# A reordered step in the state-space part of a Mamba block with a routed feed-forward: merges first, residual sum first

## The diff under test

In TensorE's program the state products (`states`) go ahead of the second projection, both `levels` go ahead of the first `ys`, and the logits stand between the two `ys`. The first output half takes bank WD0 in place of WD1; the logits go to PM1, one of the banks of the level products, and so wait for both merges. On VectorE the residual sum `x1` goes ahead of the first convolution, the second `merge` goes ahead of the decay factors (`facs`), and both gates go ahead of the routing (`top`).

```diff
@@ -263,8 +263,8 @@
             return b.c < NB - 1, b.c < NB, b.c > 0
 
 
-        SLOT = {"xnt": 0, "out": 1, "xi0": 0, "xi1": 1, "z0": 0, "z1": 1, "ua": 0, "ub": 1, "x2t": 0, "lv": 1, "y0": 1, "lg": 0,
-                "y1": 1}
+        SLOT = {"xnt": 0, "out": 1, "xi0": 0, "xi1": 1, "z0": 0, "z1": 1, "ua": 0, "ub": 1, "x2t": 0, "lv": 1, "y0": 0, "y1": 1}
+        lgt = PM[1][:].rearrange("p a c t -> p (a c t)")[:, 0:C * NE]
         consts = [(ident, "ident"), (onesm, "onesm"), (tlv, "tlv"), (tend, "tend"), (msk, "msk"), (rowmask, "rowmask"),
                   (w_in, "w_in"), (conv_w, "conv_w"), (conv_b, "conv_b"), (w_bcd, "w_bcd"), (bdt, "bdt"), (alog, "alog"),
                   (dcol, "dcol"), (w_out, "w_out"), (gw, "gw"), (gb, "gb"), (sb2, "sb2"), (iota, "iota"), (idc, "idc"),
@@ -850,7 +850,7 @@
 
                 v.wait_ge(p_lg, m.at(1, 1))
                 wait(v, v_pos, m.at(1, 0))
-                link(v.tensor_tensor(LG[:], WD[SLOT["lg"]][:, 0:C * NE].rearrange("p (c e) -> p c e", e=NE),
+                link(v.tensor_tensor(LG[:], lgt.rearrange("p (c e) -> p c e", e=NE),
                                      gb[:].unsqueeze(1).broadcast_to([P, C, NE]), ALU.add))
                 step_over()
                 for t in range(C):
@@ -919,10 +919,11 @@
                     chain["loop"], chain["k"], chain["done"] = b, 0, 0
                 elif chain["loop"] is not None:
                     chain["done"], chain["loop"], chain["k"] = chain["base"] + NCH * b.c, None, 0
+                if route:
+                    x1(m, SLOT["out"])
                 if front:
                     conv(n, 0)
                 if route:
-                    x1(m, SLOT["out"])
                     ln2(m)
                 if front:
                     conv(n, 1)
@@ -940,20 +941,19 @@
                     tok_b(n)
                 if normal:
                     ln_apply(n.next())
+                if back:
+                    merge(b, 1)
                 if front:
                     facs(n)
                 if back:
                     gate(b, 0, SLOT["y0"])
-                    merge(b, 1)
-                if back:
                     gate_z(b, 0)
+                    gate(b, 1, SLOT["y1"])
+                    gate_z(b, 1)
                 if route:
                     top(m)
                 if isinstance(b.i, int) and b.c >= NB - 1:
                     slots(m)
-                if back:
-                    gate(b, 1, SLOT["y1"])
-                    gate_z(b, 1)
                 if not isinstance(b.i, int):
                     assert chain["k"] == NCH, chain["k"]
 
@@ -1043,7 +1043,7 @@
 
 
             release = {"xnt": (a_xt, 1, 1), "xi0": (v_conv, 2, 1), "xi1": (v_conv, 2, 2), "z0": (a_z, 2, 1), "z1": (a_z, 2, 2),
-                       "x2t": (a_x2t, 1, 1), "lg": (v_lg, 1, 1), "ua": (a_ut, 2, 1), "ub": (a_ut, 2, 2), "lv": (a_e, 1, 1), "y0": (v_gate, 2, 1), "y1": (v_gate, 2, 2), "out": (v_x1, 1, 1)}
+                       "x2t": (a_x2t, 1, 1), "ua": (a_ut, 2, 1), "ub": (a_ut, 2, 2), "lv": (a_e, 1, 1), "y0": (v_gate, 2, 1), "y1": (v_gate, 2, 2), "out": (v_x1, 1, 1)}
             last_use = {}
 
             def slot(name, b):
@@ -1118,6 +1118,7 @@
                 if k == 0:
                     t.wait_ge(a_qk, b.at(1, 1))
                     wait(t, v_pos, b.at(1, -1))
+                    wait(t, v_lg, b.at(1, -1))
                 wait(t, v_m, b.at(2, k))
                 for l in (6, 5, 4):
                     w = 1 << l
@@ -1156,9 +1157,10 @@
             def logits(m):
 
                 t.wait_ge(a_x2t, m.at(1, 1))
-                ps = slot("lg", m)
+                if not (isinstance(m.i, int) and m.c == NB - 1):
+                    t.wait_ge(v_m, m.at(2, 4))
                 for c in range(C):
-                    x = t.matmul(ps[:, c * NE:(c + 1) * NE], X2T[:, c * P:(c + 1) * P], gw[:], start=True, stop=True)
+                    x = t.matmul(lgt[:, c * NE:(c + 1) * NE], X2T[:, c * P:(c + 1) * P], gw[:], start=True, stop=True)
                 x.then_inc(p_lg, 1)
 
             def ranks(m):
@@ -1205,7 +1207,7 @@
                 front, back, route = has(b)
                 n, m = b.next(), b.next(-1)
                 if not isinstance(b.i, int) or b.c == NB - 2:
-                    last_use.update({0: ("lg", m.next(-1)), 1: ("y1", m)})
+                    last_use.update({0: ("y0", m), 1: ("y1", m)})
                 if front:
                     p1(n)
                     inner(n, (0,))
@@ -1217,14 +1219,12 @@
                     t.wait_ge(v_x1, NB)
                     s_up(Tile(0, 0, QD))
                     s_down(Tile(0, 0, QD))
-                if front:
-                    inner(n, (1,))
+                if back:
+                    states(b)
                 if route and (not isinstance(b.i, int) or 1 < b.c < NB):
                     ranks(m.next(-1))
-                if back:
-                    states(b)
                 if front:
-                    inner(n, (2, 3))
+                    inner(n, (1, 2, 3))
                     p2(n, b)
                 if back:
                     levels(b, 0)
@@ -1233,15 +1233,14 @@
                 if front:
                     p3(n)
                 if back:
+                    levels(b, 1)
                     ys(b, 0)
                 if route:
                     logits(m)
                 if back:
-                    levels(b, 1)
+                    ys(b, 1)
                 if isinstance(b.i, int) and b.c >= NB - 1:
                     ranks(m)
-                if back:
-                    ys(b, 1)
 
             def prologue(b):
                 p1(b); inner(b, (0, 1, 2, 3)); p2(b, None); p3(b)
```

## The program it belongs to

```python
h = layernorm(x)
xi, z = split(h @ W_in.T)                      # 256 channels each
u  = silu(causal_conv4(xi) + conv_b)
Bm, Cm = split(u @ W_x.T)                      # 16 states
delta  = softplus(u @ W_dt.T + b_dt)
state_t = exp(delta * A) * state_{t-1} + u_t * (delta * Bm)_t
y  = (state_t . Cm_t) + u * D
x  = x + (y * silu(z)) @ W_out.T               # residual sum, x1
h  = layernorm(x)
w  = softmax(h @ gW + gb); top 3 of 15         # logits, routing
out = shared(h) + sum_k w_k * expert_k(h) + x
```

## Where the time went without the edit

| | |
|---|---|
| median of 3 executions | 967.93 us (961.4 to 970.01) |
| the profiled execution | 970.81 us, span 968.9 us |
| TensorE matmuls busy | 719.4 us (74%) |
| VectorE busy | 614.0 us (63%) |
| GpSimd busy | 584.4 us (60%) |
| ScalarE busy | 441.0 us (46%) |
| stretch 161 to 214 us, one step of the first part | TensorE 41.62, VectorE 45.59, ScalarE 23.71, GpSimd 29.84 us busy |
| stretch 452 to 530 us, last dispatches | GpSimd 59.23, TensorE 46.30, VectorE 37.10 us busy |

### One profiled run, no edit

How to read it: one execution, slowest core, us unless ns; L and a number is a source line. 1 busy time by engine, 2 the same in 40 slices (tenths; PEclk the granted TensorE clock), 3 DMA queues, 4 the chain that set the end, 5 groups by cost and what they waited for, 6 DMA issues and landing times.

```text
span 968.9 us, 20001 instructions
## 1 busy us (share of the span) xinstructions
PE 719.4 (74%) x4624; PEld 579.5 (60%) x4624; DVE 614.0 (63%) x1957; ACT 441.0 (46%) x1157; POOL 584.4 (60%) x694
## 2 busy tenths in 40 slices
PE   2757877878787886767556948777777877788992
PEld 1435665666666575556544737767777766776772
DVE  3647768888978887775534615555555555552788
ACT  1555342634444443530014416666666666565440
POOL 0100221584848676673867838888888888887221
PEclk9779979989899998896877969999999999999997
DMA  7200030040404021135323213333332333345996
GB/s 180 73 1 1 1 87 1 23 129 18 125 14 124 29 83 49 40 92 217 106 83 103 80 50 97 88 86 90 86 90 82 89 92 88 88 122 144 321 301 181
DMA packets 121523, 90.96 MB, mean 94 GB/s; under 512 B 14558, under 2 KB 111459, under 8 KB 121346
## 3 DMA queue, kind: packets, MB, share of 16 engines
q1 hardware_dynamic: 108674, 65.10, 24.4%
q0 software_dynamic: 12800, 25.30, 8.1%
HBM read 50.45 MB, written 40.94 MB: 94 GB/s over the span
## 4 chain that ended last, share of the span: by engine, by line
PE 32%; POOL 22%; issue 17%; DVE 16%; ACT 5%; DMA 5%; SPq 3%; POOLq 1%; DVEq 0%; ACTq 0%
POOL dslot L466 12%; PE PM L1282 6%; POOL dy L507 5%; DVE CA L734 4%; PE WD L1274 4%; PE WD L1073 4%; DVE OQ L1031 3%; POOL gtp L506 3%; DMA out_dram<-OQ 2%; PE WD L1143 2%; PE PA L1274 2%; PE WD L1144 2%; PE SM L1083 2%; PE WD L1099 2%; PE SM L1274 2%
## 5 line engine op out<-in xcount | busy, mean ns | idle before, releaser
L466 POOL DMA_INDIRECT dslot<-XW,PU x192 | 199.5, 1039 | 59.7 <-issue 59.7
L507 POOL DMA_INDIRECT dy<-YT,ID x208 | 210.3, 1011 | 36.4 <-POOL gtp L506 27.3
L1000 DVE COPY WS<-WE 128x642 f32 x208 | 114.4, 550 | 125.3 <-issue 101.4
L1282 PE MATMUL PM<-WS,HT 128*128 128x128 f32 x832 | 127.6, 276 | 0.0
L665 ACT ACTIVATE XTT<-WD 128x128 f32<-128x128 f32 x208 | 57.7, 278 | 122.9 <-PE WD L1266 116.8
L1282 PEld LDWEIGHTS PM<-WS,HT 128*128 128x128 f32 x832 | 110.3, 193 | 0.2
L1073 PE MATMUL WD<-XT,w_in 128*128 128x512 f32 x128 | 68.3, 663 | 38.7 <-ACT XT L531 17.1
L1274 PE MATMUL WD<-XTT,WS 128*128 128x128 f32 x416 | 69.5, 291 | 23.8 <-ACT XTT L665 22.3
L734 DVE SCALAR_TENSOR_TENSOR CA<-WD,conv_w,CA 128x1023 f32<-128x1023 f32 (+2 forms) x48 | 61.3, 1282 | 37.3 <-ACT CA L538 36.1
L1006 DVE TENSOR_TENSOR YT<-PM,WS 128x128 f32<-128x128 f32 x208 | 59.1, 284 | 40.0 <-PE PM L1282 38.2
L1143 PE MATMUL WD<-MT,UT 128*128 128x128 f32 x256 | 57.6, 312 | 31.2 <-issue 21.1
(11 more groups left out here) (161 smaller groups left out, 1578.6 us busy)
## 6 DMA issues: line engine op xcount, KB each, us to landing
XS<-dslot SPq DMA_DIRECT2D x208, 64.5 KB, 1.9
YQ<-dy SPq DMA_DIRECT2D x48, 256.0 KB, 4.7
WE<-in_we_dram SPq DMA_DIRECT2D x1, 4815.0 KB, 15.0
XL<-in_x_dram SPq DMA_DIRECT2D x8, 512.0 KB, 5.8
XR<-in_x_dram SPq DMA_DIRECT2D x8, 512.0 KB, 6.8
dacc<-ACC SPq DMA_DIRECT2D x8, 512.0 KB, 3.3
dx2t<-X2T SPq DMA_DIRECT2D x8, 512.0 KB
XQB<-dx2t SPq DMA_DIRECT2D x16, 256.0 KB, 4.8
```

Of the source, the lines that this page charges most:

```text
L466: g.indirect_dma_start(dslot.ap(), bass.IndirectOffsetOnAxis(ap=PU[:, k, t:t + 1], axis=0), XW[:, k, t, :], None).then_inc(d_sc, 16)
L507: g.indirect_dma_start(dy.ap(), bass.IndirectOffsetOnAxis(ap=ID[j.c % UN][:, 0:1], axis=0), YT[j.c % UN][:], None, bounds_check=TOPK * TOK ...
L1000: v.tensor_copy(WS[j.c % UN][:], WE[:, e]).then_inc(v_ws, 1)
L1282: x = t.matmul(o_slot(j), HT[j.c % 4][:, h], WS[j.c % UN][:, F + FH + P + h * P:F + FH + P + (h + 1) * P], start=(h == 0), stop=(h == FH - 1))
```

## Expected

The first part was bound by its eight batches' pace, about 54 us each, the path running over VectorE. Likeliest +3 a step, +18 over six, less some 2: 968 + 16 = 984 us, 8 in 10 between 966 and 1000.

## Timing with the edit

Slower: a run takes 4.6% more time than it did.

The changed kernel takes 1006.38 us (median of 4 executions, 1000.63 to 1007.6) against 964.66 us before (954.23 to 970.01). The ratio is 1.0458 with a 95% interval of 1.0353 to 1.0563: 4.6% slower. The forecast was 984 us with a range of 966 to 1000, so the direction held and the size did not. The profile before is of a further execution of 970.81 us, 0.6% above that median, so the difference of the two profiles is a little smaller than that of the medians.

The account below looks back on a forecast made before the run.

Parts of the forecast that it names:

- The idle time ahead of the second output half ends: TensorE, each step: the second merge moves ahead of decay factors and first gate, removing idling of 4.43 or 3.04 us.
- XT is held again, now by the routing; -0.7 to +1.7: ScalarE's input copy waits behind the gates' exponential, which waits for routing: 15.3 us against 16 (half clock) or about 13.5 (full).
- The residual sum in front delays the second convolution by 1.7: VectorE, each step: it waits for the output projection before the first convolution, so the second ends 1.7 us later after XT.
- A pause of some 6 us costs the clock, up to +3: TensorE idles before the next step's projections, whose next 6 us then run at half clock, about 3 us more.
- likeliest about +3: Net change per step from the convolution, XT and clock terms together; over six steps +18 us.
- Some 2 us come back at the end: GpSimd's wait for the last residual sum: some 2 us subtracted from the six steps' +18.

## Looking back

### Why the prediction was right in direction and too small

The main cause, outright: the new order leaves TensorE idle twice in each step, and behind each pause it works at half its clock while VectorE waits for its products. Keeping TensorE busy in these two pauses with products that nobody reads, with all else in the changed order, took the kernel from 1006.4 to 981.9 us (970.6 before), and a step from 63.1 to 57.8 us (54.0 before). The remaining 3.8 us of a step are waits that the order itself makes. The first pause comes from ScalarE's program order: the input copy XT, which the projections need, stands behind the exponential of the gates, which waits for the routing, which now stands behind both merges and both gates. XT ahead of that exponential and of the row copies brought the kernel to 972.5 us, ratio 1.0014, with nothing else changed back. What puts the slow products on the path is in good part the residual sum: with it alone back behind the first convolution the kernel took 984.0 us and a step 4.6 us less, although both pauses of TensorE remained (6.2 and 3.5 us against 7.4 and 4.3), with half the clock behind the first. These effects overlap and do not add up.

Point by point, in us of a step (54.0 before, 63.1 after, over four steps):

- *The idle time ahead of the second output half ends.* Right. TensorE's 3.0 to 4.4 us there are gone.
- *XT is held again, now by the routing; -0.7 to +1.7.* The mechanism was right: XT starts right after the exponential's input (DT, the logits less their maximum) is ready, 0.5 us behind it instead of 3.4. The size was low: from the start of the normalised input to the next XT it is 23.5 us against 21.4, so +2.1. In every second step GpSimd's two multiplications fall on the subtraction that gives DT, which takes 2.77 us against 0.29, 1.2 us on average. I had priced the routing from a step in which GpSimd was only scattering.
- *The residual sum in front delays the second convolution by 1.7.* Right while the clock holds: with TensorE kept busy the convolution ended 18.2 us after XT against 16.6 before, +1.6.
- *A pause of some 6 us costs the clock, up to +3.* Right: the pause was 6.2 to 8.4 us, the granted clock behind it 0.51, and the convolution's end behind XT is 20.8 us against 18.2 with TensorE kept busy, so 2.6.
- *Missed: a second pause.* The forecast had no term for it. TensorE has nothing ready before the fourth projection, which waits for the late second convolution. It pauses 4.31 us, that projection runs at or near half the clock (3.5 to 3.8 us against 2.0), and so does the small one behind it in every second step (6.9 us against 3.7). From the convolution's end to the sum for delta it is 8.9 us against 6.3 with TensorE kept busy: 2.6.
- *The sum: "likeliest about +3".* This is the step that failed, together with the missed pause. 1.6 + 2.1 + 2.6 + 2.6 is 8.9, nearly the measured 9.1. My own terms already allowed up to 6.4, and six such steps less 2 us give 1004 us, above the upper end of my own range; I took less than half of it as the likeliest, with no row that spoke for a discount.
- *Some 2 us come back at the end.* It was 7 from the last XT to the last dispatch. GpSimd waited 2.04 us for the last layer norm behind the residual sum before and does not wait after; and the product with silu(z) that GpSimd held up in the last full step before the change (4.90 us against 1.22) is not held up after it.

I had blamed the moved state products for the second pause; putting them back alone changed nothing (1007.2 us). It left a pause of 2.9 us, behind which the clock was half in two steps of four. Putting the routing back ahead of the second gate changed nothing either (1004.3 us): XT came sooner, and the output projection then waited for the gate. In the kernel before, the residual sum moved to the front alone gave 977.5 us once and 997.0 to 1001.8 us three times, always slower than before. So it has a price of its own, and whether that is 8 us or most of the loss is open: one trace, at 997.0 us, shows GpSimd's products delaying the gate in one step of 72.4 us, and nothing shows what decides between the two ends. How much of the loss each of the two pauses holds by itself was not run apart either; 2.6 and 2.6 us are read from the stretches of one run in which both were filled.

### What to carry to other kernels

When an order is changed, follow every engine's program order to the next step, not only that of the engine whose wait is removed: here VectorE's order was repaired and a copy on ScalarE, behind an exponential that nobody was in a hurry for, took over. Count each new TensorE pause together with the microseconds at half the clock behind it, look what waits for those slow products, and price both at the rows that show them. A sum of terms that the rows support is the forecast; here the discount without a row was a larger error than the missed pause. An operation that waits for another engine should not stand ahead of one that is ready: the residual sum ahead of a convolution makes every delay of the projection a delay of the next batch.

### What the runs showed of the hardware that was not expected

GpSimd's elementwise products of 128x512 and 128x1024 hold up VectorE for as long as they last, but only some of its operations. Held, each beside two such products: DT (2.77 us against 0.29), the one-hot comparison (4.93 against 0.56), a product of 24 elements (3.68 against 0.19), the product with silu(z), in the kernel before:

```profile
432.87 2.04 POOL L437 TENSOR_TENSOR DG<-ident,M 128x512 f32<-128x512 f32 x2
432.95 4.90 DVE L793 TENSOR_TENSOR U<-U,ZS 128x1024 f32<-128x1024 f32 x1
434.86 1.89 POOL L444 TENSOR_TENSOR QM<-QF,rowmask 128x1024 f32<-128x1024 f32 x1
```

Held as well is the layer norm's scaling of the input rows, which reads one tensor and two values per partition: its first two operations of 128x128 take 2.20 and 2.50 us beside GpSimd's two operations on the accumulator, where the median of all 64 is 0.34 us. So the hold is not only for operations with two inputs in SBUF:

```profile
191.48 2.17 POOL L452 TENSOR_TENSOR ACC<-X,XW 128x1024 f32<-128x1024 f32 x1
191.53 2.20 DVE L725 TENSOR_SCALAR XN<-XL,MV,RS 128x128 f32<-128x128 f32 x1 [1.83 <-POOL RS L426]
```

Not held: the convolution's operations, which read PSUM, beside the products at 217.5 to 221.4 us of the trace before the change (3.9 us for three, as everywhere). The Trainium skill (GPSIMD Engine Reference, Specifications) lists contention with VectorE instructions in a 2-port perf mode or with two SBUF inputs. The four operations of the first list read two SBUF tensors, and for them the traces agree; in which mode the scaling of the input rows ran, no run here shows. A product of two SBUF tensors of 128x128 took its usual 0.29 us (at 245.12 us before the change) beside GpSimd's smallest operation, 128x8 in 1.69 us.

The clock's level behind a pause is not told by that pause's length: 3.04 us of idling left 1.00 before the change, and with the state products put back, pauses of 2.94 and 2.95 us left the next projection at 1.98 us in two steps and at 3.78 us in two others.
